# A loop over pairs of tiles written out on three engines, and another order of the last steps

**Trace summary.** How to read it: one execution, slowest core, us unless ns; L and a number is a source line. 1 busy time by engine, 2 the same in 40 slices (tenths; PEclk the granted TensorE clock), 3 DMA queues, 4 the chain that set the end, 5 groups by cost and what they waited for, 6 DMA issues and landing times.

```text
span 616.5 us, 20240 instructions
## 1 busy us (share of the span) xinstructions
PE 535.4 (87%) x7518; PEld 467.5 (76%) x7518; DVE 427.8 (69%) x1105; ACT 440.9 (72%) x1882; POOL 401.5 (65%) x434
## 2 busy tenths in 40 slices
PE   1579788989999988989799889999889899999777
PEld 0466677888887868878688868888688788888576
DVE  4487787787778758787577866777577778777502
ACT  1387778887878848788587867788587878788421
POOL 5777777777777777777777777477674767700040
PEclk9999899999999989999899998999899999999978
DMA  7311514242333314232142423223242423202010
GB/s 221 98 30 27 106 27 86 50 73 60 65 71 56 78 30 87 47 72 62 34 82 48 86 48 66 61 37 75 47 78 46 68 63 59 65 16 59 2 25 1
DMA packets 102308, 37.18 MB, mean 60 GB/s; under 512 B 79680, under 2 KB 95145, under 8 KB 101962
## 3 DMA queue, kind: packets, MB, share of 16 engines
q1 hardware_dynamic: 88019, 21.99, 16.0%
q0 software_dynamic: 13760, 13.84, 12.7%
q10 hardware_dynamic: 440, 0.05, 0.1%
HBM read 27.11 MB, written 8.36 MB: 58 GB/s over the span
## 4 chain that ended last, share of the span: by engine, by line
PE 57%; ACT 22%; DVE 10%; issue 7%; DMA 1%; POOL 1%; ACTq 1%; SPq 0%; DVEq 0%
PE p_y L577 12%; PE p_y L566 12%; PE p_mlp L473 9%; PE p_out L442 9%; ACT y0sq L766 9%; PE p_z L502 6%; DVE emb_lo L887 5%; PE p_mlp L481 3%; DVE y0s L1015 3%; ACT sd_sb L770 2%; ACT h_sb L714 2%; ACT top_in L798 2%; ACT sd_sb L754 2%; DVE r_sb L1012 2%; ACT zt L736 1%
## 5 line engine op out<-in xcount | busy, mean ns | idle before, releaser
L384 POOL DMA_INDIRECT emb<-in_rows,idx_sb x416 | 393.7, 946 | 144.7 <-issue 124.9
L766 ACT ACTIVATE y0sq<-p_y 104x128 f32<-104x128 f32 x512 | 135.0, 285 | 27.4 <-PE p_y L566 22.6
L577 PE MATMUL p_y<-mix_sb,y0s 105*128 105x128 f32 x1024 | 140.4, 281 | 1.3 <-DVE y0s L1015 1.3
L577 PEld LDWEIGHTS p_y<-mix_sb,y0s 105*128 105x128 f32 x1024 | 130.0, 197 | 1.9 <-DVE y0s L1015 1.9
L566 PE MATMUL p_y<-ws_hi,emb_hi 128*104 128x256 f32 x256 | 84.3, 329 | 44.0 <-DVE emb_lo L887 32.0
L766 ACT ACTIVATION_READ_ACCUMULATOR y0sq<-p_y 104x1 f32 x512 | 110.3, 216 | 0.0
L1004 DVE SCALAR_TENSOR_TENSOR nbuf<-p_y,gs_out,r_sb 128x512 f32<-128x512 f32 x128 | 96.2, 752 | 4.5
L736 ACT COPY zt<-p_z 128x136 f32<-128x136 f32 x128 | 51.3, 401 | 58.8 <-PE p_z L502 58.0
L1015 DVE TENSOR_TENSOR y0s<-p_y,r_sb 104x512 f32<-104x512 f32 x128 | 88.5, 692 | 4.4
L473 PE MATMUL p_mlp<-top_in,w_sb 128*128 128x128 f32 x600 | 88.2, 288 | 1.6 <-ACT top_in L798 1.6
L781 ACT ACTIVATE y1sq<-p_y,gs_out 128x512 f32<-128x512 f32 x128 | 87.2, 681 | 1.4 <-PE p_y L577 1.3
(11 more groups left out here) (135 smaller groups left out, 758.3 us busy)
## 6 DMA issues: line engine op xcount, KB each, us to landing
z_pairs<-zt SPq DMA_DIRECT2D x60, 136.0 KB
emb<-in_rows,idx_sb POOLq DMA_INDIRECT x416, 2.5
zs<-z_pairs SPq DMA_DIRECT2D x60, 64.0 KB
dense_x<-in_dense SPq DMA_DIRECT2D x16, 128.0 KB
top_in<-in_dense SPq DMA_DIRECT2D x15, 128.0 KB, 2.1
zs<-z_pairs SPq DMA_DIRECT2D x45, 32.0 KB
wl_raw<-in_wl_pairs SPq DMA_DIRECT2D x1, 1280.0 KB, 6.7
w_sb<-in_w SPq DMA_DIRECT2D x1, 1280.0 KB, 9.7
```

Source lines behind the costliest of these rows:

```text
L384: nc.gpsimd.indirect_dma_start(emb[b][:, i, h, :], None, rows, bass.IndirectOffsetOnAxis(ap=idx[:, b, blk:blk + 1], axis=0),).then_inc(row ...
L577: last = nc.tensor.matmul(p_y1[m][:, g * P:(g + 1) * P], y0s[m][:, g, :], mix_sb[:].rearrange("r j p -> r (j p)"), start=True, stop=True)
L766: last = nc.scalar.activation(y0sq[:, m, g, :], p_y0[m][0:ROWS, g * E:(g + 1) * E], ACT.Square, accum_out=ss[:, m, g:g + 1])
```

**Old kernel.**

| | before |
|---|---|
| median of 3 runs | 619.79 us |
| the profiled execution | 618.45 us |
| its span | 616.5 us |
| mean granted clock of TensorE | 0.972 |
| PE busy | 535.4 us (87%) |
| ACT busy | 440.9 us (72%) |
| DVE busy | 427.8 us (69%) |
| POOL busy | 401.5 us (65%) |
| chain that ended last | PE 57%, ACT 22%, DVE 10%, issue 7% |

**Task.**

```python
e = jnp.stack([tbl_n[ids[:, n]] for n in range(26)], axis=1)   # 2048 x 26 x 64
x = layer_norm(dense_t @ Wd.T, gd, bd)                         # 256 -> 128
y = layer_norm(jnp.einsum('bnd,ed->bne', e, Ws), gs, bs)       # 64 -> 128
y = jnp.einsum('bne,pn->bep', y, Wsi)                          # 26 -> 32
y = jnp.swapaxes(layer_norm(y, gsi, bsi), 1, 2)
T = jnp.concatenate([x[:, None, :], y], axis=1)                # 33 x 128 for a sample
Z = jnp.einsum('bnd,bmd->bnm', T, T)                           # products of pairs
out = layer_norm(Z[:, TRIL_I, TRIL_J] @ Wl.T, gl, bl)          # 528 -> 512, the first 384 are kept
h = jnp.concatenate([out[:, :384], dense_t], axis=1)
h = jnp.maximum(h @ W_top1 + b_top1, 0.0)                      # 640 -> 512
h = jnp.maximum(h @ W_top2 + b_top2, 0.0)                      # 512 -> 256
return h @ W_top3                                              # 256 -> 1
```

**Modification.** PE, ACT and DVE write out all 16 tiles, with no loop. In the steps behind tile 15, tile 13's `top3_matmul` on PE and `y_copy` on ACT stand ahead of the pair products and `z_copy` of tile 15's last chunk, not behind them; tile 14's `top_in` is written by DVE in place of ACT. The list of queues for the 28 transfers gets another pattern.

```diff
-LAST_QUEUES = ["pool", "sp", "pool", "act", "sp", "pool", "sp", "pool"]
+LAST_QUEUES = ["pool", "sp", "act", "pool", "sp", "pool", "sp"]
...
-        def walk(engine, pair):
-            pair(0)
-            pair(1)
-            with engine.Fori(2, LAST_PAIR) as it:
+        def walk(pair):
+            for it in range(TILES // 2):
                 pair(it)
-            pair(LAST_PAIR)
...
@@ PE, before_z
-                if k == 1 and exists(t - 3):
-                    top3_matmul(t - 3)
...
@@ PE, step
                 if exists(t):
                     before_z(it, b, k)
+                if k == 1 and exists(t - 3):
+                    top3_matmul(t - 3)
                 if is_chunk(s - 2):
                     z_matmul(s - 2, k)
...
@@ ACT, step
+                if k == 1 and is_last(t - 1):
+                    y_copy(t - 3)
                 if is_chunk(s - 2):
                     z_copy(it, b, k)
...
-                if k == 1 and exists(t - 3):
+                if k == 1 and exists(t - 3) and exists(t):
                     y_copy(t - 3)
-                if k == 2 and exists(t - 2):
+                if k == 2 and exists(t - 2) and exists(t):
                     act.wait_ge(z_tp, at_least(t - 1))
...
@@ DVE, step
+                if k == 2 and is_last(t - 1):
+                    dve.wait_ge(z_tp, LAST)
+                    for kc in range(ZK):
+                        last = nc.vector.tensor_scalar(top_in[:, kc, :], p_mlp[:, kc * P:(kc + 1) * P], c("gl", kc),
+                                                       c("bl", kc), ALU.mult, ALU.add)
+                    last.then_inc(z_t_ready, 1)
```

More of the change, by code:

```diff
@@ L647, in last_tile @@
                 last.then_inc(top3_mm, 1)
-            walk(pe, pair)
+            walk(pair)
             for k in range(CHUNKS):
@@ L840, in last_tile @@
                 y_copy(LAST)
-            walk(act, pair)
+            walk(pair)
             for k in range(CHUNKS):
@@ L1075, in last_tile @@
                                         ALU.add, ALU.max).then_inc(last_h2_dve, 1)
-            walk(dve, pair)
+            walk(pair)
             for k in range(CHUNKS):
```

**Effect.** The edit saved 3.7% of the run time.

| | before | after |
|---|---|---|
| median | 619.62 us (618.1 to 622.44) | 596.82 us (595.31 to 598.45) |
| ratio, 95% interval | | 0.9627 (0.9584 to 0.9671) |
| profiled execution, its span | 618.45 us, 616.5 us | 597.35 us, 595.6 us |
| mean granted clock of TensorE | 0.972 | 0.989 |
| PE, ACT, DVE busy | 535.4, 440.9, 427.8 us | 528.4, 439.5, 430.1 us |

The kernel is 22.8 us faster. ACT and DVE are busy as long as before, PE 7.0 us less; what went is idle time and TensorE's low clock.

What follows compares the result with a forecast made beforehand. The prediction took the chain of PE, ACT and DVE as the bound, with PE busiest. From 619.8 us it took 21.0 for the jumps and 4.2 for the end, 594.6, and gave 595.0 us, range 590 to 601.

Steps and rivals of the forecast that it cites:

- The jumps: Tiles 3 to 14: removing the four jumps back takes off 21.0 us, 390.3 us down to 369.3.
- "a little": Part of the 21.0 us beside nearly 5 for each jump: loop tiles slower than written-out ones, given no size.
- the tile of 33.57 us: Tile 14, already written out, took 33.57 us; eleven such tiles were put at 369.3 us.
- The end: After the last pair products: with y's copy first, tile 14's transposes follow at once, 4.2 us off PE's chain.
- Half a us from a better clock: The 40 products at the end, 154 ns each: perhaps half a us more comes back from the clock.
- The gathers do not take over: One gather with issue takes 1.25 us, 32.4 us for 26, under the tile's 33.57.
- The rival, written-out code that isn't fetched ahead: Ten former loop tiles each pause 2.95 us, 29.5 in all, ending near 624 us; chance of slower 0.03.
- the sum: Whole kernel: 619.8 - 21.0 - 4.2 = 594.6 us, given as 595.0 us.

**Why the prediction was right.**

The main cause of the 22.8 us is PE's fetch of the loop's code at each of the four jumps back: the four tiles behind a jump took 19.15 us more than four written-out tiles. The evidence for the fetch: with the loop put back in the changed kernel it took 617.13 us, and with the same loop and an instruction that announces the jump ahead 598.53. In the first, the transfer of PE's code starts 1.0 to 1.6 us behind PE's branch instruction, in the second 1.5 to 2.1 us ahead of it.

- **The jumps, 21.0 us forecast.** The measured stretch from the eighth chunk of tile 3 to that of tile 14 became 19.60 us shorter. The method, to read the cost from tile times and not from the pause, held: the pauses are 2.5 to 3.0 us each, 10.9 us for four, little more than half of it. Another 7.7 us is PE's products at the lower clock: in that stretch PE was busy 357.14 us before and 349.40 after, at a mean granted clock of 0.98 and 1.00. The last 1.0 us is in neither. By tiles, the four behind a jump took 4.8 us more than a written-out one, and the other six of the loop 0.1 more; the forecast named nearly 5 for each jump and "a little" for loop tiles that are slower.
- **The loop's form without its jumps** is a small part at most. With tiles 4 to 13 in five loops of one iteration each, so without a jump, the kernel took 599.50 us, and the stretch in one profile 374.24 us, 3.5 above the written-out one; the intervals of the timed runs overlap, and in the kernel before the six loop tiles without a jump cost 0.6 us in all. Where the 3.5 us went stays open.
- **The step that was mis-sized** is the tile of 33.57 us that was carried to all eleven. It came from one tile, the last but one; written-out tiles took 33.70 on average, 1.4 us more over eleven. That is the whole difference between 21.0 and 19.60.
- **Whose jump it was** the forecast left open. With PE alone written out and ACT and DVE still looping, the kernel took 596.14 us, and the stretch 370.71, the same as with all three. As far as these runs can tell, PE's jump is the whole of it.
- **The end, 4.2 us forecast from y's copy put first.** Confirmed: with the loop left in and the new end alone the kernel took 617.13 us beside 621.17, 4.0 less (1.7 to 6.3 by the interval), and by the traces the 40 products of the top layer start 4.58 us earlier, counted from the same chunk. The forecast was that the transposes would follow the pair products at once; they start 0.33 us behind them, 4.19 before, and wait for DVE's normalised output. DVE's three copies take 1.06 us, ACT's took 1.17. The pieces were not run apart, so what the queue pattern or DVE's copies did by themselves is read from the trace only: the 18 products that need the 28 transfers start where PE's product before them ends, before and after.
- **Half a us from a better clock** at the 40 products did not come: 6.10 us for 6.15, with a mean granted clock of 0.76 for 0.75. They took 7.55 at 0.61 in the run that had the loop and the new end.
- **The gathers do not take over.** Confirmed: 1.25 us for one as before, and their other waits fell from 19.8 to 3.2 us.
- **The rival, written-out code that isn't fetched ahead**, so that each former loop tile pauses and the kernel takes 624 us, did not happen: between tile 3's mark and tile 14's PE is never idle for more than 1.14 us at a time.
- **What the sum didn't have** is the start: chunk 8 of tile 3 came 3.3 us later after the change (154.39 for 151.08 us), which took back part of the gain in the profiled execution. The code there is the same, and in six profiled kernels with the same first tiles the mark lies anywhere from 151.08 to 154.39 us. One of them, with PE alone written out, has it at 152.08. The stretches at low clock fall differently in each. Whether where they fall depends on the change stays open.

The Trainium skill, page "Runtime: NRT & Kernel Launch", section "Instruction fetch mechanics", says that a taken branch to code outside of the two pages at hand must fetch its target first, and that kernels therefore prefer to be written out. The runs agree for PE, with 2.3 to 3.0 us of pause for a jump, and 0.21 when the first jump is announced. PE's code comes in blocks of 16 KB here; how many of them an engine keeps, no run shows. ACT's and DVE's jumps cost nothing that could be seen, and hardly any code was fetched for them: with those two in the loop and PE written out, the other instruction queue made 2 transfers between 230 and 500 us, a stretch with three jumps, and 15 with all three written out.

**What to carry to other kernels.**

Cost a loop's jump by the time of a whole iteration against one that is written out: the pause in the chain is only part, and the engine's low clock behind it is most of the rest. Find the engine whose code is fetched anew at the jump and which the others wait for (here PE), and write out that one alone, or announce the jump: both gave what writing out all three gave, within the intervals of the timed runs. At the end of a run, look for a small copy that waits behind transfers on its engine while it frees a bank that the next products need.

**What the runs showed of the hardware that was not expected.**

- Whether a loop fetches its code anew depends on the engine. PE's loop did: its instruction queue (q8) moved 1.15 MB in the kernel before and 0.98 MB written out. ACT's and DVE's loops did not: the other queue (q14) moved 0.16 MB with the two in a loop and PE written out, and 0.25 MB with all three written out. Between 230 and 500 us q14 made this many transfers (count, MB, share) with PE alone written out, and then in the changed kernel:

```profile
q14 instruction: 2, 0.02, 0.0%
```

```profile
q14 instruction: 15, 0.12, 0.1%
```

  PE has much the most code, 15036 products and weight loads in the whole run against 1879 instructions on ACT and 1108 on DVE. Whether this is why PE alone has to fetch again was not tested.
- An announced jump moved the start of the fetch, and not its size: with the loop and the announcement q8 moved 1.10 MB and q14 0.17 MB.
